# State-space chunks: u first, z between the convolution taps, output projection behind x_proj

### What is the reference?

```python
xz = jnp.einsum('bld,ed->ble', x, in_w)            # 256 -> 2*512
u, z = jnp.split(xz, 2, axis=-1)
u = silu(causal_conv(u, conv_w, 4 taps) + conv_b)
x_dbl = jnp.einsum('bld,ed->ble', u, xproj_w)      # dt rank 16, B 16, C 16
dt = softplus(x_dbl[..., :16] @ dt_w.T + dt_b)
h_t = exp(dt*A) * h_{t-1} + dt * B * u             # 512 channels x 16 states
y = einsum(h, C) + u * D
y = y * silu(z)
out = jnp.einsum('bld,ed->ble', y, out_w)
```

### What was edited?

No operation of the arithmetic is taken out. The tile numbers of nearly all side work move. For the chunks prepared during s = 0, 1 and 2, u goes first (tiles 0 to 6 on TensorE), conv and z alternate (8 to 21), both SiLUs are at tile 25 of ScalarE, x_proj is at 28, the output projection of the previous chunk at 29 and 30, and dt, its product with u and its transfers come earlier. During s = 3 the next batch's front runs later than that, and the SiLUs stay apart. The gated y is written over `dtu` and not over `u`, so the waits on both buffers change. The gates move to tiles 10, 30 (26 in s = 3), 42 and 58. The list SLOTS gets its irregular part in the last chunk of a batch.

```diff
--- before.py
+++ after.py
@@ -1197,7 +1197,7 @@
 GN = IC * GB
 M = GN * QN
 XD = DR + 2 * NS
-SLOTS = [g % 6 for g in range(24)] + [g % 5 for g in range(10)] + [g % 6 for g in range(30)]
+SLOTS = [g % 6 for g in range(48)] + [int(slot) for slot in "0213405234012345"]
 
 
 def state_space(nc, sem, io, y, moe, x3):
@@ -1249,38 +1249,45 @@
 
         at = lambda *steps: dict(zip(steps, range(len(steps))))
         each = lambda name, *steps: {m: [(name, c)] for m, c in at(*steps).items()}
-        FIN = {"vector": {8: [("gate", 3)], **each("add", 22, 25)},
-               "tensor": each("out", 19, 21)}
-        OWN = {"tensor": each("z", 4, 6, 9, 11),
-               "scalar": {**each("z", 9, 10, 13, 14), 16: [("zsilu",)]},
-               "vector": {24 + 16 * k: [("gate", k)] for k in range(3)}}
-        NORM = {"vector": {27: [("out_stat",)]}, "gpsimd": {32: [("out_stat",)]},
+        FIN = {"vector": {10: [("gate", 3)], **each("add", 31, 33)},
+               "tensor": each("out", 29, 30)}
+        FIN3 = {"vector": {10: [("gate", 3)], **each("add", 41, 43)},
+                "tensor": each("out", 38, 40)}
+        OWN = {"tensor": each("z", 10, 14, 17, 21),
+               "scalar": {**each("z", 13, 17, 20, 24), 25: [("zsilu",)]},
+               "vector": {30: [("gate", 0)], 42: [("gate", 1)], 58: [("gate", 2)]}}
+        OWN3 = {"tensor": each("z", 7, 9, 13, 14),
+                "scalar": {**each("z", 12, 13, 15, 16), 18: [("zsilu",)]},
+                "vector": {26: [("gate", 0)], 42: [("gate", 1)], 58: [("gate", 2)]}}
+        NORM = {"vector": {35: [("out_stat",)]}, "gpsimd": {39: [("out_stat",)]},
                 "scalar": {54 + i: [("out_norm", i)] for i in range(TT)},
                 "sync": {63: [("out_norm",)]}}
-        PREP2 = {"sync": {29: [("y_load",)]}, "vector": {38: [("in_stat", 0)]}, "gpsimd": {39: [("in_stat", 0)]},
+        PREP2 = {"sync": {35: [("y_load",)]}, "vector": {42: [("in_stat", 0)]}, "gpsimd": {43: [("in_stat", 0)]},
                  "scalar": each("in_norm0", *range(54, 54 + TT))}
         PREP3 = {"vector": {1: [("in_stat", 1)]}, "gpsimd": {1: [("in_stat", 1)]},
-                 "tensor": each("xnT", 12, 13, 14, 15),
-                 "scalar": {**{m: [("in_norm1", c) for c in cs] for m, cs in {5: (0, 1), 6: (2, 3), 7: (4, 5), 8: (6, 7)}.items()},
-                            **each("xnT", 15, 17, 18, 19)}}
-        CHAIN = {"sync": {39: [("bc",)], **{50 + 4 * c: [("dt_out", c)] for c in range(3)}, 62: [("dt_out", 3)],
-                          55: [("dt_in", 0)], 61: [("du_in", 0)]},
-                 "tensor": {**each("conv", 23, 25, 27, 29), 36: [("xproj",)], **each("dt", 40, 41, 43, 45)},
-                 "scalar": {**each("conv", 26, 28, 30, 32), 33: [("silu",)], 38: [("xproj",)], 39: [("halo",)],
-                            **each("dt", 43, 44, 46, 48), 49: [("softplus", 0)], 51: [("softplus", 1)]},
-                 "gpsimd": {48 + 4 * c: [("dtu", c)] for c in range(IC)}}
-        FRONT = {**CHAIN, "tensor": {**each("u", 12, 14, 16, 18), **CHAIN["tensor"]},
-                 "scalar": {**each("u", 15, 17, 19, 21), **CHAIN["scalar"]}}
-        FRONT0 = {**CHAIN, "tensor": {**each("u", 16, 17, 18, 20), **CHAIN["tensor"]},
-                  "scalar": {**each("u", 20, 21, 22, 23), **CHAIN["scalar"]}}
-        WEIGHTS = {"sync": {32: [("weights",)]}}
+                 "tensor": each("xnT", 15, 16, 17, 18),
+                 "scalar": {**{m: [("in_norm1", c) for c in cs] for m, cs in {5: (0, 1), 7: (2, 3), 9: (4, 5), 11: (6, 7)}.items()},
+                            **each("xnT", 17, 18, 19, 20)}}
+        FRONT = {"sync": {32: [("bc",)], **each("dt_out", 48, 52, 56, 60), 50: [("dt_in", 0)], 53: [("du_in", 0)]},
+                 "tensor": {**each("u", 0, 2, 4, 6), **each("conv", 8, 12, 15, 19), 28: [("xproj",)],
+                            **each("dt", 33, 34, 36, 38)},
+                 "scalar": {**each("u", 3, 5, 7, 9), **each("conv", 11, 15, 18, 22), 25: [("silu",)], 31: [("xproj",)],
+                            32: [("halo",)], **each("dt", 36, 37, 39, 41), 42: [("softplus", 0)], 44: [("softplus", 1)]},
+                 "gpsimd": each("dtu", 43, 47, 51, 55)}
+        FRONT0 = {"sync": {41: [("bc",)], **each("dt_out", 57, 60, 62, 63), 58: [("dt_in", 0)], 61: [("du_in", 0)]},
+                  "tensor": {**each("u", 19, 20, 22, 23), **each("conv", 24, 26, 28, 31), 37: [("xproj",)],
+                             **each("dt", 43, 44, 46, 48)},
+                  "scalar": {**each("u", 21, 22, 24, 26), **each("conv", 27, 29, 31, 33), 34: [("silu",)], 40: [("xproj",)],
+                             41: [("halo",)], **each("dt", 46, 47, 49, 51), 52: [("softplus", 0)], 54: [("softplus", 1)]},
+                  "gpsimd": each("dtu", 53, 57, 60, 63)}
+        WEIGHTS = {"sync": {34: [("weights",)]}}
 
         def beside(who, b, s, m):
 
             first, last = isinstance(b, int) and b == 0, isinstance(b, int) and b == NB - 1
             before = (b, s - 1) if s else None if first else (b - 1, QB - 1)
             after = (b, s + 1) if s < QB - 1 else None if last else (b + 1, 0)
-            for table, where in ((FIN, before), (OWN, (b, s)), (NORM, None if s or first else (b - 1, None)),
+            for table, where in ((FIN3 if s == QB - 1 else FIN, before), (OWN3 if s == QB - 1 else OWN, (b, s)), (NORM, None if s or first else (b - 1, None)),
                                  (WEIGHTS, (b, s)),
                                  (PREP2, (b + 1, None) if s == 2 and not last else None),
                                  (PREP3, (b + 1, None) if s == 3 and not last else None),
@@ -1354,18 +1361,22 @@
 
         def local_slot(op, s):
 
-            kind = op[0]
+            kind, c = op[0], op[1] if len(op) > 1 else 0
             if kind == "xnT":
-                return op[1]
+                return c
             if kind == "z":
-                return CHUNK_SLOTS * (s + 1) + op[1]
-            return CHUNK_SLOTS * s + 4 + {"u": 0, "conv": 4, "xproj": 8, "dt": 9}[kind] + (op[1] if len(op) > 1 else 0)
+                return CHUNK_SLOTS * (s + 1) + (c if s == QB - 1 else 5 + 2 * c)
+            if kind == "conv" and s:
+                return CHUNK_SLOTS * s + 4 + 2 * c
+            if kind == "u" and s:
+                return CHUNK_SLOTS * s + c
+            return CHUNK_SLOTS * s + {"u": 4, "conv": 8, "xproj": 12, "dt": 13}[kind] + c
 
         def out_slot(b, s):
 
             if isinstance(b, int) and b == NB - 1 and s >= QB - 2:
                 return BATCH_SLOTS * b, BATCH_SLOTS
-            local = BATCH_SLOTS + local_slot(("conv", 0), 1) if s == QB - 1 else local_slot(("conv", 0), s + 2)
+            local = BATCH_SLOTS + local_slot(("dt", 0), 1) if s == QB - 1 else local_slot(("dt", 0), s + 2)
             return BATCH_SLOTS * b, local + (4 if s == QB - 2 else 0)
 
         def slot_of(op, b, s):
@@ -1643,10 +1654,12 @@
                         act.wait_ge(S["halo_ok"], q + 2)
                     elif kind == "u":
                         need(act, dt_out[op[1]], 16 * q)
+                        need(act, S["dtu_ok"], IC * (q - 1) + op[1] + 1)
                         nc.scalar.copy(upad[:, op[1], TAPS - 1:], R).then_inc(S["a_free"], 1)
                     elif kind == "conv":
                         c = op[1]
-                        need(act, S["o_full"], 2 * (q - 1))
+                        need(act, S["sum_ok"], GN // 2 * (q - 1))
+                        need(act, S["dtu_ok"], IC * (q - 1))
                         nc.scalar.activation(u[:, p, c], R, ACT.Identity, bias=cb[:, d, c:c + 1]).then_inc(S["a_free"], 1)
                     elif kind == "z":
                         need(act, S["gate_ok"], IC * q)
@@ -1667,7 +1680,7 @@
                     elif kind == "dt":
 
                         c = op[1]
-                        need(act, S["bu_ok"], product(b, s - 1, 0))
+                        need(act, S["o_full"], 2 * (q - 1))
                         need(act, du_out[c], 16 * (q - 1))
                         nc.scalar.activation(dtu[:, p, c], R, ACT.Abs, bias=dtb[:, d, c:c + 1])
                         nc.scalar.activation(dt[:, c], R, ACT.Relu, bias=dtb[:, d, c:c + 1]).then_inc(S["a_free"], 1)
@@ -1741,8 +1754,9 @@
                     elif kind == "gate":
                         k = op[1]
                         dve.wait_ge(S["z_ok"], q + 1)
+                        dve.wait_ge(du_out[k], 16 * q + 16)
                         dve.wait_ge(S["sum_ok"], GN // 2 * q + 2 * k + 2)
-                        y = u[:, p, k] if d == 0 else u[:, p, k, ::-1]
+                        y = dtu[:, p, k] if d == 0 else dtu[:, p, k, ::-1]
                         nc.vector.tensor_tensor(y, ps_y[:, :], sz[:, k], ALU.mult).then_inc(S["gate_ok"], 1)
                     elif kind == "add":
                         j = op[1]
@@ -1828,8 +1842,6 @@
                         c = op[1]
                         if c == 0:
```

(6 more changed lines are left out.)

### Where does the old version spend its time?

The page is one execution under the profiler, slowest core; times in us unless marked ns, Lnnn a source line. Parts: engine busy times, 40 slices in busy tenths (PEclk is TensorE's granted clock), DMA queues, the critical chain, the costliest instruction groups (busy, mean ns, idle before and its releaser), DMA issues. The chain is left out here.

```text
span 8311.1 us, 93030 instructions
## 1 busy us (share of the span) xinstructions
PE 6520.0 (78%) x25353; PEld 3068.8 (37%) x25353; DVE 5161.9 (62%) x6712; ACT 3369.8 (41%) x5974; POOL 4274.6 (51%) x2638
## 2 busy tenths in 40 slices
PE   7889999877777577777777777777678687669997
PEld 3444444434455322222222222222223222446665
DVE  6666666636411178887888878888888888431113
ACT  2334444442000155555555555556555555211111
POOL 3221222200122277787877778777877788223333
PEclk8999999988778788888888888888888788679999
DMA  4222233313234333333333333332333233222224
GB/s 89 60 54 52 60 63 63 58 52 99 73 91 100 84 86 86 72 88 78 94 78 76 81 84 90 90 75 73 93 75 98 65 89 75 93 57 47 56 58 107
DMA packets 416599, 636.78 MB, mean 77 GB/s; under 512 B 62534, under 2 KB 227718, under 8 KB 413766
## 3 DMA queue, kind: packets, MB, share of 16 engines
q1 hardware_dynamic: 377110, 569.68, 27.7%
q0 software_dynamic: 38960, 60.97, 4.0%
HBM read 489.85 MB, written 147.10 MB: 77 GB/s over the span
## 5 line engine op out<-in xcount | busy, mean ns | idle before, releaser
L1540 POOL TENSOR_TENSOR ss_h<-ss_h,ss_C 128x1024 f32<-128x1024 f32 x1024 | 2404.0, 2369 | 602.4 <-ACT ss_hs L1605 252.1
L1594 ACT ACTIVATE ss_ps_e<-ss_dtr,ss_A 128x512 f32<-128x512 f32 x2048 | 1375.0, 688 | 831.2 <-DVE ss_h L1721 523.9
L1721 DVE TENSOR_TENSOR_SCAN ss_h<-ss_ps_e,ss_hs,ss_h 128x512 f32<-128x512 f32 x1024 | 1250.8, 1269 | 266.7 <-ACT ss_ps_e L1594 264.6
L1721 DVE TENSOR_TENSOR_SCAN ss_h<-ss_ps_e,ss_h 128x512 f32<-128x512 f32 x1024 | 1186.2, 1206 | 283.5 <-ACT ss_ps_e L1594 282.0
L403 ACT ACTIVATE at_pt<-at_psT 128x512 f32<-128x512 f32 (+3 forms) x1536 | 711.8, 490 | 1063.0 <-PE at_psT L575 798.4
L1774 PE MATMUL ss_ps_r<-ss_dtu,ss_rep 128*128 128x512 f32 x768 | 537.2, 788 | 750.1 <-DVE ss_h L1706 540.8
L1788 PE MATMUL ss_ps_y<-ss_h,ss_sel 128*32 128x512 f32 x4096 | 993.1, 627 | 12.7 <-POOL ss_h L1540 12.4
L1706 DVE TENSOR_TENSOR ss_h<-ss_ps_r,ss_B 128x2048 f32<-128x2048 f32 x384 | 871.0, 2268 | 133.2 <-PE ss_ps_r L1774 68.0
L457 DVE TENSOR_REDUCE at_mx<-at_ring 128x1 f32<-128x512 f32 (+3 forms) x1536 | 783.7, 552 | 210.4 <-PE at_ring L548 128.7
L1548 POOL TENSOR_TENSOR ss_h<-ss_dur,ss_B 128x1024 f32<-128x1024 f32 x256 | 598.1, 2359 | 241.7 <-PE ss_ps_y L1788 235.8
L545 PE MATMUL at_ring<-at_Ks,at_Qs 96*128 96x512 bf16 (+3 forms) x1536 | 516.6, 351 | 62.9 <-DVE at_mx L457 52.4
(11 more groups left out here) (240 smaller groups left out, 9184.3 us busy)
## 6 DMA issues: line engine op xcount, KB each, us to landing
ss_dtr<-ss_scr_dt SPq DMA_DIRECT2D x512, 256.0 KB, 4.8
ss_B<-ss_scr SPq DMA_DIRECT2D x128, 256.0 KB, 5.0
ss_scr_dt<-ss_upad SPq DMA_DIRECT2D x128, 256.0 KB, 2.0
ss_dur<-ss_scr_du SPq DMA_DIRECT2D x512, 64.0 KB
ss_C<-ss_scr SPq DMA_DIRECT2D x256, 128.0 KB, 6.0
at_scr<-at_parts SPq DMA_DIRECT2D x32, 768.0 KB, 3.9
at_Qs<-at_scr SPq DMA_DIRECT2D x192, 128.0 KB, 4.8
at_Ks<-at_scr SPq DMA_DIRECT2D x192, 128.0 KB, 7.0
```

Source lines behind the costliest of these rows:

```text
L1540: nc.gpsimd.tensor_tensor(x, x, C4[:, 2 * half:2 * half + 2], ALU.mult).then_inc(S["g_ok"], 1)
L1594: nc.scalar.activation(ps_e[:, m % E], dtr[:, k % 2, G % GB], ACT.Exp, scale=A[:, d, G, n:n + 1]).then_inc(S["exp_ok"], 1)
L1721: nc.vector.tensor_tensor_scan(x, ps_e[:, m % E], x, hs[:, G, n:n + 1] if s % CH else 0.0, ALU.mult, ALU.add).then_inc(S["h_ok"], 1)
```

### How long did it take before?

| what | value |
|---|---|
| median of three executions | 8306.56 us (8283.45 to 8352.67) |
| profiled execution, its span | 8312.88 us, 8311.1 us |
| mean granted TensorE clock | 0.856 |
| PE, DVE, ACT, POOL busy over the span | 78%, 62%, 41%, 51% |
| chunk work, 32 chunks | from about 2,900 us to about 7,200 us |
| DVE busy in slices 18 to 34 of 40 | 8 tenths, one slice 7 |

### What was expected?

The prediction took VectorE to bound the kernel while the chunks run. Four shortened waits (64, 48, 70, 40 us) sum to about 220 us, 180 us after some comes back: 8125 us, range 8020 to 8250 us, 8 times in 10.

### Faster or slower?

The edit cost 2.8% of the run time.

The changed kernel takes 8548.53 us (8511.57 to 8556.56, four executions) beside 8295.01 us of the kernel before in the same comparison: ratio 1.0284, 95% interval 1.0225 to 1.0342. It is slower by 2.8%, where 2% faster was forecast.

The account below looks back on a forecast made before the run.

Parts of the forecast that it names:

- What bounds the stage: While the chunks run, VectorE was taken to bound the kernel, busy 491.80 of 600 us, its idle time in short waits.
- It can only shorten waits: Claim that the change takes out none of VectorE's busy time and only shortens waits; four kinds should shrink, about 220 us.
- The gate of the last channel group two tiles later: VectorE's 2.50 us wait there for TensorE's sums should shrink by about 2 us in 32 chunks, 64 us.
- The two SiLUs together: Pairing them on ScalarE saves table loads and should shorten VectorE's 3.98 us stand: 2 us in 24 chunks, 48 us.
- dt earlier at the start of a chunk: A chunk's first tile, 2.92 us late because dt is loaded back late, should gain 3 us in 24 chunks, 70 us.
- The new list of slots: GpSimd's slots no longer reused so soon, three tight ones of VectorE remaining: 5 us per batch, 40 us.
- What would come back: Gate 0 at tile 30 delaying sums and the next batch's later first-chunk chain cut about 220 us to 180 us.
- The way to the other side: Sums waiting for the late gate, 4 us per chunk, and late chain, 15 us per batch: 250 us lost, 8375 us.

### Why was the prediction wrong?

**The main cause.** The forecast was 8125 us, faster by 2%; the kernel took 8549 us, slower by 2.8%. The new tables put several pieces of side work right behind matmuls that wait for VectorE: convs, z and x_proj, whose results ScalarE must take out two or three tiles later, and the output projection, which VectorE adds as soon. The matmuls ahead of them are the spread (the copy of dt*u into the one buffer `ps_r`) and the sum over states; the waits for VectorE show at the spreads. TensorE works in order, so they started late: x_proj, its input ready, stood behind a spread that left TensorE idle for 9.6 us in each of three chunks of a batch; ScalarE stood before taking them out, its four exps in stock ran out, and VectorE, the engine that bounds the stage, stood. The number that shows it: with eight pieces of conv, z and x_proj moved by one or two tiles in TensorE's order and nothing else touched, the changed kernel took 8278.85 us, ratio 0.9944 to the kernel before where it had been 1.0284. A batch fell from 556.4 to 525.6 us; it had been 529.0 before the change.

**What bounds the stage: right.** VectorE is the busiest engine in the chunks in both traces, 491.80 and 473.39 of 600 us, and its idle time is what changed.

**"It can only shorten waits": this is the step that failed.** The sum listed four waits that would shrink and took the new places of the moved work as free. That no work is added says nothing of waits: VectorE's idle time in one batch rose from 96 to 125 us, and with the eight pieces moved it was 96 us again. In three of its four chunks it stood about 10, 9 and 9 us at the two adds of the output projection, and about 8 us each at tiles 16 to 19 behind conv and z.

**The gate of the last channel group two tiles later, 64 us: the size right, the gate wrong.** VectorE waited 76.0 us at the gates between 3600 and 6800 us before and nothing after, 3 us per chunk. But all 24 waits, of 2.2 to 5.5 us, were at gate 0, that of the first group, at tile 24. It moved by six tiles (by two in the last chunk of a batch), a move which the forecast booked as a cost. The gate of the last group had waited for nothing. The size came out by luck.

**The two SiLUs together, 48 us: mis-sized.** Apart they had cost VectorE 1.8 and 3.5 us in a chunk; together they cost 4.84 us. The gain is about 0.5 us in two of the three chunks of a batch and 1.2 us in the other, under 20 us in all. ScalarE does save two loads of 1.28 us, but the stock of exps now has to bridge one hold of 6.4 us and not two shorter ones. The Trainium skill, in "ScalarE: Activation LUTs", section "What ACT_TABLE_LOAD costs", puts a switch to another table set at about 2.66 us, of which about 1283 ns are the load and the rest a drain. The load takes 1.28 us in this trace too, but no drain shows: ScalarE is idle for less than 0.1 us before and behind each load of the stage, and the measurement decides.

**dt earlier at the start of a chunk, 70 us: right at the place named.** ScalarE's wait for that load fell from 222.5 to 5.0 us in 3200 us. VectorE's wait for the exp at a chunk's first tile, 2.5 to 3 us and 6.7 in the third chunk (4.5 of which go with the list of slots alone), is gone. In the first three chunks 1.3 to 2.1 us are new at tile 4: ScalarE stands 6 us before it takes out the first piece of u, which TensorE now has right behind the spread of tile 0.

**The new list of slots, 40 us: right.** With the list alone in the kernel before, the time was 8273.09 us beside 8314.24, 41 us less. GpSimd's wait for the sums fell from 184.6 to 63.7 us in 3200 us, and VectorE's products met the three tight slots, at tiles 16, 32 and 48 of the last chunk.

**What would come back: looked for in the wrong place.** It was to be gate 0 at tile 30 and the late front of the next batch, 40 us in all. Gate 0 was where the gain at the gates lay, and no sum of TensorE waited for it. The last chunk of a batch did grow, by 12.3 us, 98 us in eight batches; of these 7.6 went when its conv and z were moved ahead of the waiting matmuls, and the list of slots alone makes that chunk 3.3 us longer. In it VectorE's products wait 11.9 us for TensorE's sums, where before the change they waited for none. TensorE stands 13.3 us there before the spread of tile 12, with two z behind it.

**The way to the other side** (sums that wait for the late gate, and a late front that stalls each batch's start, 8375 us, chance 4%) was not what happened. It rightly had TensorE's queue kept waiting in each chunk, but by another thing: the spreads waited for VectorE's products, and not the sums for the gate. The waits that flipped the sign could have been read from the diff: the old table had x_proj at tile 36, where the order holds no spread, and its convs at odd tiles, with the projection long done; the new one has x_proj at tile 28 and the second conv at tile 12, both right behind a spread, and the projection and both adds within five tiles of x_proj. A place behind a spread is not always dear: the old table had three pieces of u at tiles 12, 14 and 16, behind two spreads and a sum, and VectorE's waits for the exps at tiles 16 to 18, where the SiLU of z also stood, were 1.4 to 3.4 us.

**Output projection behind x_proj.** Moving it ahead of x_proj (tiles 22 and 24) in the changed kernel gave 1.0166; moving x_proj alone from 28 to 27 gave 1.0176. With the projection moved alone, ScalarE still stood 10.28 us before it took x_proj out, and VectorE, free of the adds, stood 4 to 5 us for the exp behind it. Together with the eight moves the kernel took 8167.48 us, ratio 0.9799: about what had been forecast for the change, and reached with tables that the forecast did not have.

**What stays open.** With the eight moves and the projection ahead of x_proj, the last chunk of a batch is still 148.2 us, 5 us more than before the change. The list of slots alone accounts for 3.3 of them, and VectorE's products wait 16.9 us there for TensorE's sums. How the rest divides between the late front and the adds and norms moved with it was not taken apart.

### What carries over to other kernels?

When side work is placed beside a main loop by tile numbers, each piece starts when the instruction ahead of it on its engine is released, not at its tile. Before pricing the waits that a new table removes, list for each moved piece what stands directly ahead of it in that engine's order, what that waits for, and how many tiles lie between it and its consumer; a piece behind a matmul that waits for the bounding engine should go one place ahead of it, or have a later consumer. And when one late piece has two victims, freeing one brings out the wait of the other: here 28.3 us per batch went at the adds, and 10.1 us were gained.

### What did the runs show of the hardware?

TensorE pays a second time for having waited. Stretches of the changed kernel around the 9.64 us of idle time (stretch, length, busy time of PE, PEld, DVE, ACT, POOL, granted clock, DMA share, GB/s):

```profile
4106.00:4115.00 9.00, 9.00 (x29) 2.84 (x27) 8.31 (x7) 7.42 (x13) 9.00 (x5) 1.00 0.10 31
4115.00:4125.00 10.00, 0.36 (x2) 0.16 (x1) 5.85 (x5) 7.45 (x12) 8.37 (x5) 0.62 0.16 43
4118.00:4120.00 2.00, 0.00 (x0) 0.00 (x0) 0.85 (x1) 1.99 (x5) 0.37 (x2) 0.50 0.00 0
4125.00:4133.00 8.00, 8.00 (x12) 2.13 (x13) 3.74 (x4) 0.41 (x1) 1.88 (x1) 0.62 0.37 77
4126.00:4128.00 2.00, 2.00 (x4) 0.44 (x3) 2.00 (x3) 0.00 (x0) 0.88 (x1) 0.50 0.93 195
4133.00:4145.00 12.00, 12.00 (x51) 7.03 (x49) 5.83 (x6) 3.79 (x9) 8.85 (x4) 1.00 0.74 208
```

The granted clock is 1.00 ahead of it, while TensorE is busy without a break. It is 0.62 on average over the idle stretch and over the next 8 us, with 0.50 in the two short stretches inside them, which is the lower of the two levels, 1.2 GHz. Then it is 1.00 again. The eight matmuls of x_proj, which fall into it, took 5.70 us; with x_proj one tile earlier (in the run with the eight moves, in s = 0 and 1) they took 3.63 us. So a piece put behind a long wait was late by the wait and then slower by up to 2.1 us: in s = 0, 1 and 2 of the changed kernel x_proj took 5.7, 4.6 and 4.2 us. Its place one tile earlier did not always save it, for in s = 2 of the run with the eight moves it took 5.33 us in half of the batches.
